# A transformer layer with a mixture of experts: the first expert weights become the stationary operand, in float16 parts

## Chip, core and metric

The kernel runs on one core of a Trainium2 chip (trn2). The metric is the device time of one execution in microseconds, as the median of several runs. In what follows PE is the matrix engine TensorE (PEld its weight loads, PEldq instructions of its sequencer), DVE the vector engine, ACT the scalar engine, POOL is GpSimd and SP the engine that issues most DMAs.

## What is computed

The layer has two halves. For `x` of 2 x 1024 tokens of 128 values, all float32:

```
x = layernorm(x + attention(x))          # 16 heads of 64, output projection and bias
mixed = x @ wqkv.T                       # 3 x 8 numbers a token: q, k, v over the experts
logits = softmax(q[:, None] * k[None, :]) @ v
top 2 experts of 8 per token, scores = softmax of their two logits
for each (token, chosen expert e):
    a, g = split(x @ w1[e].T, 2)         # w1[e]: 2*352 x 128
    out = (silu(a) * g) @ w2[e].T * score   # w2[e]: 128 x 352
x = layernorm(x + sum of the two out)
```

## The kernel before

**Layout.** The work has two parts. `attention` does the heads in 16 pairs of 16 steps each (eight pairs for each batch of 1024 tokens). `mixture` does the expert part. The routing of batch 0 (its layer norm, mixing, top two, ranks) is spread over the steps of pairs 9 to 15 by the table `FRONT_WORK`, with small jobs of PE in `FRONT_JOBS`; a job uses the one PSUM bank `misc`, and the queue of jobs is counted by `s_misc` (PE) and `s_used` (who reads it). The routing of batch 1 is done at the start of `mixture` and in the first nine iterations of its loop (`LATE_WORK`).

**Sorted tokens.** Each token appears twice, once for each chosen expert. Its row (128 values, where it belongs, its weight) is sent by an indirect DMA of POOL (L1315, `send_rows`, 16 of them a batch, each of 128 rows) to its place in a list in HBM that is sorted by expert. The list of a batch is 23 blocks of 128 rows (`NBB`), each block belonging to one expert, whose number stands in `owner_i`. SP fetches the blocks (`fetch_block`), block i + 23 only once block i has gone home.

**The loop over 46 blocks.** Every engine runs its own copy of the loop, in its own order, and they meet by semaphores. For block i:

- PE loads the owner into a register (L1221), makes the hidden products `hidden(i)`: `x_hi` and `x_lo` (128 tokens, transposed, split in two parts in the 4-byte type float32r) are the stationary operand, and the weights of the owner move, 352 columns of `a` and 352 of `g`, three products each (L1182 to L1184: high x high, high x low, low x high). The weights are sliced with the register, `w1_hi[:, bass.ds(owner_of, 1), o:o + F]`.
- PE turns the tokens of block i + 2 (L1173), turns the hidden values of block i - 1 in three transposes (L1192, `turn_hidden`), and makes the down projection of block i - 2 (L1206, `down`: three float32 products, which run as six passes, against slices of `w2` by the register).
- ACT makes the silu of `a` (L1274), the high part of the tokens of block i + 2 (L1268), and weighs the result of block i - 2 into one of 16 buffers `yb` (L1280), waiting from block 16 on until the buffer has been scattered.
- DVE copies the turned hidden values of block i - 1 out of PSUM (L1408, L1409), gates (`silu * g`, L1402), makes the low part of the tokens (L1396), and then a piece of routing for batch 1 (`LATE_WORK`), or of the final layer norm of batch 0 (`final_part`, from iteration 31 on: 11 parts, one an iteration).
- POOL scatters each weighted block home (L1332), an indirect DMA into HBM. Ahead of its loop stand both `send_rows(0)` and `send_rows(1)`; the second waits for the routing of batch 1, done in the loop's step 7.

Ahead of the loop ACT rounds the eight experts' first weights to their high parts (L1233) and DVE makes the low parts (L1346). After the loop SP gathers the rows of batch 1 (`fetch_home`), and DVE and ACT normalise and store them.

Of the kernel before, what the change touches and what calls it, by code (L numbers as in the profile page):

```python
# [13 lines left out]
P = 128  # L14
# [31 lines left out]
FRONT_JOBS = {(10, 15): ("turnx", 0), (11, 15): ("turnx", 1), (12, 15): ("mix", 0), (14, 15): ("rank", 0)}  # L46
# [21 lines left out]
LATE_RANK = 4  # L68
FRONT_SCALAR = {(13, 9): "products", (14, 4): "logits"}
# [5 lines left out]
F_CHUNKS = [(0, 128), (128, 128), (256, 96)]  # L75
# [48 lines left out]
class Front:  # L124

    def __init__(self, nc, ctx, y, v):
# [10 lines left out]
        self.pv = first_values[:, end:end + 2 * TB * E * E].bitcast(F32).rearrange("p (t e f) -> p t e f", e=E, f=E)  # L137
        self.stats = sb("stats", [P, T, 6], F32)
# [299 lines left out]
def attention(nc, io, mem):  # L438
# [3 lines left out]
    with ExitStack() as ctx:  # L442
# [121 lines left out]
        def _(pe):  # L564
# [154 lines left out]
            for pp in range(PAIRS):  # L719
                par = pp % 2  # L720
                jobs, job = jobs_of(pp), first_job(pp)
                for s in range(PCH):
# [7 lines left out]
                    if s in jobs:  # L730
                        kind, k, number = jobs[s]
                        j = job + number
                        if kind == "turn":
                            turn_output(1 - par, k, j, 4 * pp)
                        if kind == "add":
                            project_output(1 - par, j, 16 * pp)
                        if kind == "maxima":
                            turn_maxima(k, j, PCH * pp + (16 if k else 24))
                        if kind == "project":
                            pe.wait_ge(s_used, j)  # L740
                            project(pp + 2, k, misc[:]).then_inc(s_misc, 1)
                        if kind == "values":
                            pe.wait_ge(s_used, j)
                            values_of(value, misc[:]).then_inc(s_misc, 1)
                            value += 1
                        if kind == "turnx":
                            turn_tokens(k, j)
                        if kind == "mix":
                            pe.wait_ge(f.s_wg, 16)
                            pe.wait_ge(s_used, j)  # L750
                            front_mix(nc, f, misc, range(TB)).then_inc(s_misc, 1)
                        if kind == "rank":
# [158 lines left out]
        def _(dve):  # L911
# [43 lines left out]
            def take_front(kind, half, job):  # L955
# [3 lines left out]
                if kind == "mix":  # L959
                    nc.vector.tensor_copy(f.mixed[:].rearrange("p t c -> p (t c)"),  # L960
                                          misc[:, 0:TB * 3 * E]).then_inc(s_used, 1)
                if kind == "rank":
                    nc.vector.tensor_copy(f.ranked[:], misc[:, 0:TB * E + E]).then_inc(s_used, 1)
# [53 lines left out]
            for pp in range(PAIRS):  # L1017
                par = pp % 2
                jobs, job = jobs_of(pp), first_job(pp)
                for s in range(PCH):  # L1020
# [21 lines left out]
                    if kind in ("turnx", "mix", "rank"):  # L1042
                        take_front(kind, k, job + number)
                    front_at(nc, dve, "vector", f, pp, s)
                late = jobs.get(PCH - 1, (None, 0, 0))
# [4 lines left out]
def mixture(nc, io, mem):  # L1050
# [3 lines left out]
    FINAL = NBB + 8  # L1054
    PARTS = 8 + REFINED

    with ExitStack() as ctx:  # L1057
# [6 lines left out]
        w1_hi = mem["flat"][:, TB * H * VW:][:, 0:4 * E * F].bitcast(F32R).rearrange(  # L1064
            "p (e f) -> p e f", e=E)
        w1_lo = sb("w1_lo", [P, E, 2 * F], F32R)
        w2 = sb("w2", [P, E, 3, D], F32)
        xb = sb("xb", [P, NBB, ROW], F32)
        x_hi = sb("x_hi", [P, 2, P], F32R)
        x_lo = sb("x_lo", [P, 2, P], F32R)  # L1070
        silu = sb("silu", [P, 2, F], F32)
        he = sb("he", [P, 2, F], F32)
        heT = sb("heT", [P, 2, 3 * P], F32)
# [5 lines left out]
        a_of = lambda i: bank[:, 0 if i % 2 == 0 else 6, 0:F]  # L1079
        g_of = lambda i: bank[:, 1 if i % 2 == 0 else 7, 0:F]  # L1080
        x_of = lambda i: bank[:, 2 + i % 2, 0:P]
        heT_bank, y_bank, rank_bank = bank[:, 4, 0:3 * P], bank[:, 5, 0:D], bank[:, 5, 2 * D:2 * D + TB * E + E]
# [12 lines left out]
        s_xt, s_xhi, s_xlo, s_h, s_silu = (sem(n) for n in ("s_xt", "s_xhi", "s_xlo", "s_h", "s_silu"))  # L1095
        s_he, s_het, s_heT, s_ymm, s_yb = (sem(n) for n in ("s_he", "s_het", "s_heT", "s_ymm", "s_yb"))
# [5 lines left out]
        def _(sp):  # L1102
            for e in range(E):
                sp.dma_start(w2[:, e, 0:2, :], io["w2T"][e:e + 1, 0:2 * P, :].rearrange(
                    "o (c p) h -> p (o c) h", p=P)).then_inc(s_w2, 16)
                sp.dma_start(w2[0:F - 2 * P, e, 2, :], io["w2T"][e:e + 1, 2 * P:F, :].rearrange(
# [37 lines left out]
        def _(pe):  # L1144
# [30 lines left out]
            def hidden(i, owner_of):  # L1175
# [3 lines left out]
                for out, o in ((a_of(i), 0), (g_of(i), F)):  # L1179
                    w_hi = w1_hi[:, bass.ds(owner_of, 1), o:o + F].rearrange("p e f -> p (e f)")  # L1180
                    w_lo = w1_lo[:, bass.ds(owner_of, 1), o:o + F].rearrange("p e f -> p (e f)")
                    nc.tensor.matmul(out, x_hi[:, i % 2, :], w_hi, start=True, stop=False)  # L1182
                    nc.tensor.matmul(out, x_hi[:, i % 2, :], w_lo, start=False, stop=False)  # L1183
                    mm = nc.tensor.matmul(out, x_lo[:, i % 2, :], w_hi, start=False, stop=True)  # L1184
                mm.then_inc(s_h, 1)

            def turn_hidden(i):
                pe.wait_ge(s_he, i + 1)
                if i >= 1:
                    pe.wait_ge(s_heT, i)  # L1190
                for c, (off, n) in enumerate(F_CHUNKS):
                    tr = nc.tensor.transpose(heT_bank[0:n, c * P:(c + 1) * P], he[:, i % 2, off:off + n], mem["ident"][:])  # L1192
                tr.then_inc(s_het, 1)

            def down(i, owner_of):
                if i >= 1:
                    pe.wait_ge(s_yb, i)
                if i == LATE_RANK:
                    f.wait_part(pe, 1, "count", 0)
                    front_rank(nc, f, rank_bank).then_inc(s_rank, 1)  # L1200
                pe.wait_ge(s_heT, i + 1)
                if i == LATE_RANK:
                    pe.wait_ge(s_ranked, 1)
                for c, (off, n) in enumerate(F_CHUNKS):
                    w = w2[0:n, bass.ds(owner_of, 1), c, :].rearrange("p e d -> p (e d)")
                    mm = nc.tensor.matmul(y_bank, heT[0:n, i % 2, c * P:(c + 1) * P], w, start=(c == 0),  # L1206
# [10 lines left out]
            for i in range(B * NBB + 2):  # L1217
# [7 lines left out]
                if 1 <= i < B * NBB + 1:  # L1225
                    turn_hidden(i - 1)
                if i >= 2:
                    down(i - 2, owners[i - 2])

        @block.scalar  # L1230
        def _(act):
            def high_weights(e):
                nc.scalar.copy(w1_hi[:, e, :], w1[:, e, :]).then_inc(s_whi, 1)  # L1233

            act.wait_ge(f.s_w1, 16 * E)
            high_weights(0)
# [27 lines left out]
            def take_block(i):  # L1264
# [3 lines left out]
                nc.scalar.copy(x_hi[:, i % 2, :], x_of(i)).then_inc(s_xhi, 1)  # L1268

            def silus(i):  # L1270
                act.wait_ge(s_h, i + 1)
                if i >= 2:
                    act.wait_ge(s_he, i - 1)
                nc.scalar.activation(silu[:, i % 2, :], a_of(i), ACT.Silu).then_inc(s_silu, 1)  # L1274

            def weigh(i):
# [3 lines left out]
                nc.scalar.activation(yb[:, i % YB, :], y_bank, ACT.Copy,  # L1280
# [9 lines left out]
            for i in range(B * NBB + 2):  # L1290
# [4 lines left out]
                if i >= 2:  # L1295
                    weigh(i - 2)
                if FINAL + PARTS <= i < FINAL + PARTS + TB // 2:
                    apply_norm(2 * (i - FINAL - PARTS))
                    apply_norm(2 * (i - FINAL - PARTS) + 1)
# [11 lines left out]
        def _(pool):  # L1311
# [25 lines left out]
        def _(dve):  # L1337
# [56 lines left out]
            def split_block(i):  # L1394
                dve.wait_ge(s_xhi, i + 1)
                nc.vector.tensor_tensor(x_lo[:, i % 2, :], x_of(i), x_hi[:, i % 2, :], ALU.subtract).then_inc(s_xlo, 1)  # L1396

            def gated(i):
                dve.wait_ge(s_silu, i + 1)
                if i >= 2:  # L1400
                    dve.wait_ge(s_het, i - 1)
# [31 lines left out]
            for i in range(B * NBB + 1):  # L1433
                if i >= 1:
                    take_hidden(i - 1)
                if i < B * NBB:
                    gated(i)
# [6 lines left out]
                if FINAL <= i < FINAL + PARTS:  # L1444
                    final_part(0, i - FINAL)
# [61 lines left out]
```

## Time and profile before

| | us |
|---|---|
| median of 3 runs (849.13 to 851.08) | 850.44 |
| the profiled execution | 850.34 |
| its span in the profile | 848.6 |

| engine | busy us in the span | share |
|---|---|---|
| PE | 764.9 | 90% |
| PEld | 525.9 | 62% |
| DVE | 537.9 | 63% |
| ACT | 683.6 | 81% |
| POOL | 677.9 | 80% |

The granted clock of PE over the span was 0.967 of its 2.4 GHz. The profile is one execution. Matmuls are pipelined: their records overlap, so the distance between two starts, and not the duration, is what one costs in a stream. A record of the sequencer shows how long the instruction itself ran; what it costs the sequencer is the distance to the next one. Attention fills the span up to about 689 us, the expert loop's first block begins at about 720 us.

### The profile page before, as it was taken

To read this page: it belongs to the slowest core of one execution; us is meant where nothing else is said; L and a number is where in the kernel's file an instruction comes from. 1 tells how busy PE (TensorE), PEld (TensorE's weight loads), DVE (VectorE), ACT (ScalarE), POOL (GpSimd) and SP (SyncE) were. 2 spreads that over 40 slices of the span, in tenths; PEclk is the share of its full clock that TensorE was granted. 3 is DMA by queue.
4 is the path that set the end of the run, shared out by engine and by line. 5 is a ranking of instruction groups with operands and counts; after the bars stand their busy time and mean duration, and the time that the engine had idled before them with its cause. 6 is when DMAs were issued, how large, how long until landed. Compare 5 with 4: busy or idle time off the path is not lost. (4 is left out here: it accounts for less than half of the span.)

```text
span 848.6 us, 22271 instructions
## 1 busy us (share of the span) xinstructions
PE 764.9 (90%) x9183; PEld 525.9 (62%) x9183; DVE 537.9 (63%) x906; ACT 683.6 (81%) x844; POOL 677.9 (80%) x438
## 2 busy tenths in 40 slices
PE   2899999999999999999999999999989853999891
PEld 0346565656565666666666566676657543899890
DVE  6857666666666666667676666766765145765573
ACT  3899999999999898999999899989988954344352
POOL 5789888878888888889898998888999975077741
PEclk9999999999999999999999999999999985999996
DMA  5603047303030303031121213040300031213312
GB/s 177 152 2 70 11 117 109 77 5 79 2 80 2 79 2 79 11 71 37 44 65 50 64 52 96 18 110 6 79 2 5 2 88 54 52 53 93 103 41 87
DMA packets 43138, 49.30 MB, mean 58 GB/s; under 512 B 6785, under 2 KB 27655, under 8 KB 42912
## 3 DMA queue, kind: packets, MB, share of 16 engines
q1 hardware_dynamic: 39872, 43.31, 21.1%
q0 software_dynamic: 2496, 4.24, 1.5%
q8 instruction: 75, 1.23, 0.6%
q10 hardware_dynamic: 672, 0.33, 0.2%
q14 instruction: 23, 0.19, 0.1%
HBM read 14.28 MB, written 9.25 MB: 28 GB/s over the span
## 5 line engine op out<-in xcount | busy, mean ns | idle before, releaser
L862 POOL TENSOR_TENSOR pl<-p,ph 128x1024 f16<-128x1024 f32 x256 | 541.4, 2132 | 74.0 <-ACT ph L765 73.6
L916 DVE TENSOR_REDUCE mx<-mps 128x1 f32<-128x1024 f32 x249 | 304.2, 1222 | 133.4 <-PE mps L600 130.8
L764 ACT ACTIVATE p<-sps,escale 128x1024 f32<-128x1024 f32 x256 | 286.2, 1118 | 49.6 <-PE sps L580 43.7
L765 ACT ACTIVATE ph<-sps,escale 128x1024 f16<-128x1024 f32 x256 | 284.7, 1112 | 0.0
L675 PE MATMUL pair_bank<-v,ph 128*128 128x65 f16 x2048 | 215.3, 193 | 10.1 <-POOL pl L862 8.2
L675 PEld LDWEIGHTS pair_bank<-v,ph 128*128 128x128 f16 x2048 | 190.8, 97 | 47.7 <-POOL pl L862 17.2
L677 PE MATMUL pair_bank<-v,ph 128*128 128x64 f16 x2048 | 214.9, 195 | 0.0
L679 PE MATMUL pair_bank<-v,pl 128*128 128x65 f16 x2048 | 214.5, 192 | 0.0
L677 PEld LDWEIGHTS pair_bank<-v,ph 128*128 128x128 f16 x2048 | 190.4, 97 | 28.3 <-issue 0.3
L579 PE MATMUL sps<-q_hh,k_hl 128*128 128x512 f16 x512 | 195.1, 381 | 1.8 <-ACT ph L765 1.4
L580 PE MATMUL sps<-q_lm,k_h 65*128 65x512 f16 x512 | 195.8, 382 | 0.0
L679 PEld LDWEIGHTS pair_bank<-v,pl 128*128 128x128 f16 x2048 | 190.1, 99 | 0.0
L600 PE MATMUL mps<-k_hl,q_hh 128*128 128x512 f16 x498 | 149.0, 381 | 4.7 <-DVE mx L916 4.5
L579 PEld LDWEIGHTS sps<-q_hh,k_hl 128*128 128x128 f16 x512 | 50.5, 99 | 62.5 <-issue 2.5
L580 PEld LDWEIGHTS sps<-q_lm,k_h 65*128 65x128 f16 x512 | 50.3, 98 | 60.4 <-issue 1.3
L1332 POOL DMA_INDIRECT home<-yb,xb x46 | 45.7, 994 | 25.1 <-ACT yb L1280 16.0
L1315 POOL DMA_INDIRECT sorted<-rows,where_i x32 | 35.2, 1101 | 38.1 <-DVE where_i L396 26.4
L600 PEld LDWEIGHTS mps<-k_hl,q_hh 128*128 128x128 f16 x498 | 41.8, 98 | 28.5 <-DVE mx L916 7.6
L1274 ACT ACTIVATE silu<-bank 128x352 f32<-128x352 f32 x46 | 21.3, 464 | 30.3 <-PE bank L1184 30.3
L945 DVE TENSOR_TENSOR y<-pair_bank,y 128x512 f32<-128x512 f32 x30 | 20.7, 690 | 37.2 <-PE pair_bank L657 37.2
L1280 ACT ACTIVATE yb<-bank,xb 128x128 f32<-128x128 f32 x46 | 16.9, 368 | 31.7 <-PE bank L1206 29.1
L1206 PE MATMUL bank<-w,heT 128*128 (+1 forms) x276 | 39.3, 279 | 2.2 <-ACT yb L1280 1.6
(256 smaller groups left out, 960.8 us busy)
## 6 DMA issues: line engine op xcount, KB each, us to landing
q_hh<-hi SPq DMA_DIRECT2D x60, 128.0 KB, 2.3
q_lm<-lo SPq DMA_DIRECT2D x30, 128.0 KB, 2.4
k_h<-hi SPq DMA_DIRECT2D x30, 128.0 KB, 2.5
k_hl<-hi SPq DMA_DIRECT2D x29, 128.0 KB, 2.4
k_hl<-lo SPq DMA_DIRECT2D x29, 128.0 KB, 2.5
sorted<-pad SPq DMA_DIRECT2D x1, 2990.0 KB, 18.7
xb<-sorted SPq DMA_DIRECT2D x46, 65.0 KB, 2.0
v<-in_w1T SPq DMA_DIRECT2D x8, 352.0 KB, 3.8
```

What stands on the lines that cost most here:

```text
L579: nc.tensor.matmul(out, k_hl[:, par, a, k], q_hh[:, par, a, q], start=True, stop=False)
L580: mm = nc.tensor.matmul(out, k_h1[0:HD + 1, par, a, k], q_lm[0:HD + 1, par, a, q], start=False, stop=True)
L600: mm = nc.tensor.matmul(out[:, kh * 512:(kh + 1) * 512], q_hh[:, par, a, qt * P:(qt + 1) * P], k_hl[:, par, a, kh * 512:(kh + 1) * 512], s ...
L675: nc.tensor.matmul(O[:, q, :], ph[:, buf, w], vt[:, 0:HD + 1], start=(kk == 0 and kt == 0 and q == 0), stop=False, skip_group_check=True)
L677: nc.tensor.matmul(O[:, q, 0:HD], ph[:, buf, w], vt[:, HD + 1:VW], start=False, stop=False, skip_group_check=True)
L679: mm = nc.tensor.matmul(O[:, q, :], pl[:, buf, w], vt[:, 0:HD + 1], start=False, stop=(kk == CH // 2 - 1 and kt == 1 and q == 3), skip_gro ...
L764: nc.scalar.activation(p32[:, n % 4, :], sps[:, n % 2, :], ACT.Exp, bias=EXP_BIAS, scale=escale[:, 0:1])
L765: nc.scalar.activation(ph[:, n % 4, :], sps[:, n % 2, :], ACT.Exp, bias=EXP_BIAS, scale=escale[:, 0:1]).then_inc(s_exp, 1)
L862: nc.gpsimd.tensor_tensor(pl[:, n % 4, :], p32[:, n % 4, :], ph[:, n % 4, :], ALU.subtract).then_inc(s_subp, 1)
L916: nc.vector.tensor_reduce(mx[:, i // TB, i % TB:i % TB + 1], src, AX.X, ALU.max).then_inc(s_mx, 1)
L1206: mm = nc.tensor.matmul(y_bank, heT[0:n, i % 2, c * P:(c + 1) * P], w, start=(c == 0), stop=(c == len(F_CHUNKS) - 1))
L1332: nc.gpsimd.indirect_dma_start(io["home"][:, :], bass.IndirectOffsetOnAxis(xb[:, i % NBB, D:D + 1].bitcast(I32), 0), yb[:, i % YB, :], Non ...
```

## The change

Seven edits belong together.

1. The hidden products swap their operands. A 128-column slice of the owner's weights becomes the stationary operand and the tokens move (128 columns), for three chunks of `a` and three of `g`, three products each: 18 products with 18 weight loads. The parts of weights and tokens are float16. `F_CHUNKS` becomes 112, 112 and 128 hidden values; each load still takes 128 columns, so the chunks overlap in what they load.
2. The hidden values then lie with the hidden index on the partitions, as the down projection wants them: the three transposes and DVE's two copies go, and the loop is one iteration shorter (`down(i - 1)`). The two products have two semaphores (`s_a`, `s_h`), the result has two banks.
3. Float16 needs a scale: the highest absolute value of all first weights is found in attention's pairs 13 and 14, by eight reductions and one more of DVE (`TOP_AT`), two more jobs of PE (`w1turn`, `w1top`) and three small operations. Copies become scaled ones, low parts a `scalar_tensor_tensor`; silu and gating undo the scale.
4. `send_rows(1)` moves from ahead of POOL's loop into it, ahead of the scatter of block 5.
5. The final parts of batch 0 begin at iteration 35 (`FINAL = NBB + 12`) and are done two an iteration.
6. The rank products of batch 1 no longer make PE wait for their reader in the same iteration.
7. The loads of `w2` follow the new chunks.

```diff
-F_CHUNKS = [(0, 128), (128, 128), (256, 96)]
+F_CHUNKS = [(0, 112), (112, 112), (224, 128)]
+W1_TOP = 16384.0
+X_UNIT = 2048.0
+TOP_AT = {(13, 4): 0, (13, 6): 1, (13, 7): 2, (13, 9): 3, (13, 12): 4, (13, 14): 5, (14, 0): 6, (14, 2): 7}
...
+                    if (pp, s) in TOP_AT:
+                        e = TOP_AT[pp, s]
+                        dve.wait_ge(f.s_w1, 16 * E)
+                        nc.vector.tensor_reduce(f.w1_tops[:, e:e + 1], f.w1[:, e, :], AX.X, ALU.max,
+                                                apply_absolute_value=True).then_inc(f.s_w1_top, 1)
...
-                for out, o in ((a_of(i), 0), (g_of(i), F)):
-                    w_hi = w1_hi[:, bass.ds(owner_of, 1), o:o + F].rearrange("p e f -> p (e f)")
-                    w_lo = w1_lo[:, bass.ds(owner_of, 1), o:o + F].rearrange("p e f -> p (e f)")
-                    nc.tensor.matmul(out, x_hi[:, i % 2, :], w_hi, start=True, stop=False)
-                    nc.tensor.matmul(out, x_hi[:, i % 2, :], w_lo, start=False, stop=False)
-                    mm = nc.tensor.matmul(out, x_lo[:, i % 2, :], w_hi, start=False, stop=True)
-                mm.then_inc(s_h, 1)
-
-            def turn_hidden(i):
-                pe.wait_ge(s_he, i + 1)
-                if i >= 1:
-                    pe.wait_ge(s_heT, i)
-                for c, (off, n) in enumerate(F_CHUNKS):
-                    tr = nc.tensor.transpose(heT_bank[0:n, c * P:(c + 1) * P], he[:, i % 2, off:off + n], mem["ident"][:])
-                tr.then_inc(s_het, 1)
+                for out, o, done in ((a_of(i), 0, s_a), (g_of(i), F, s_h)):
+                    for c, (off, n) in enumerate(F_CHUNKS):
+                        w_hi = w1_hi[:, bass.ds(owner_of, 1), o + off:o + off + P].rearrange("p e f -> p (e f)")
+                        w_lo = w1_lo[:, bass.ds(owner_of, 1), o + off:o + off + P].rearrange("p e f -> p (e f)")
+                        part = out[:, c * P:(c + 1) * P]
+                        nc.tensor.matmul(part, w_hi, x_hi[:, i % 2, :], start=True, stop=False)
+                        nc.tensor.matmul(part, w_lo, x_hi[:, i % 2, :], start=False, stop=False)
+                        mm = nc.tensor.matmul(part, w_hi, x_lo[:, i % 2, :], start=False, stop=True)
+                    mm.then_inc(done, 1)
...
-                    mm = nc.tensor.matmul(y_bank, heT[0:n, i % 2, c * P:(c + 1) * P], w, start=(c == 0),
+                    mm = nc.tensor.matmul(y_of(i), he[0:n, i % 2, c * P:(c + 1) * P], w, start=(c == 0),
                                           stop=(c == len(F_CHUNKS) - 1))
...
-                nc.scalar.copy(w1_hi[:, e, :], w1[:, e, :]).then_inc(s_whi, 1)
+                nc.scalar.activation(w1_hi[:, e, :], w1[:, e, :], ACT.Copy, scale=f.w1_scale[:, 0:1]).then_inc(s_whi, 1)
...
-            pool.wait_ge(s_ids, 2)
-            pool.wait_ge(s_rows1, 4)
-            f.wait_part(pool, 1, "weight", 0)
-            f.wait_part(pool, 1, "where", 1)
-            send_rows(1)
             for i in range(B * NBB):
+                if i == LATE_SEND:
+                    pool.wait_ge(s_ids, 2)
+                    pool.wait_ge(s_rows1, 4)
+                    f.wait_part(pool, 1, "weight", 0)
+                    f.wait_part(pool, 1, "where", 1)
+                    send_rows(1)
...
-                nc.vector.tensor_tensor(w1_lo[:, e, :], w1[:, e, :], w1_hi[:, e, :], ALU.subtract).then_inc(s_wlo, 1)
+                nc.vector.scalar_tensor_tensor(out=w1_lo[:, e, :], in0=w1[:, e, :], scalar=f.w1_scale[:, 0:1],
+                                               in1=w1_hi[:, e, :], op0=ALU.mult, op1=ALU.subtract).then_inc(s_wlo, 1)
...
-                nc.vector.tensor_tensor(he[:, i % 2, :], silu[:, i % 2, :], g_of(i), ALU.mult).then_inc(s_he, 1)
-
-            def take_hidden(i):
-                dve.wait_ge(s_het, i + 1)
                 if i >= 2:
                     dve.wait_ge(s_ymm, i - 1)
-                nc.vector.tensor_copy(heT[:, i % 2, 0:2 * P], heT_bank[:, 0:2 * P])
-                nc.vector.tensor_copy(heT[0:F - 2 * P, i % 2, 2 * P:], heT_bank[0:F - 2 * P, 2 * P:]).then_inc(s_heT, 1)
+                nc.vector.scalar_tensor_tensor(out=he[:, i % 2, :], in0=g_of(i), scalar=f.h_unit[:, 0:1],
+                                               in1=silu[:, i % 2, :], op0=ALU.mult, op1=ALU.mult).then_inc(s_he, 1)
```

## Rows read from the trace of the kernel before

**Rows 1.** Busy time of each engine by stretch, windows view, with the columns' names.

```profile
core 0: us, PE busy (x) PEld busy (x) DVE busy (x) ACT busy (x) POOL busy (x), PEclk, DMA share, GB/s
740.00:760.00 20.00, 20.00 (x151) 19.62 (x150) 13.09 (x45) 9.26 (x28) 13.87 (x15) 1.00 0.15 48
580.00:600.00 20.00, 20.00 (x280) 12.73 (x278) 15.71 (x21) 19.68 (x23) 19.35 (x11) 1.00 0.13 30
720.00:724.00 4.00, 3.95 (x14) 3.82 (x15) 1.30 (x6) 1.68 (x3) 0.00 (x0) 0.50 0.50 111
```

**Rows 2.** Timeline of PE, one block: start, duration, line, count.

```profile
768.25 0.27 PE L1173 MATMUL bank<-ident,xb 128*128 128x128 f32 x1
768.36 0.49 PE L1192 MATMUL bank<-ident,he 128*128 128x128 f32 x3
768.68 0.83 PE L1206 MATMUL bank<-w,heT 128*128 x6
769.27 0.41 PE L1182 MATMUL bank<-v,x_hi 128*128 x1
...
770.32 0.27 PE L1173 MATMUL bank<-ident,xb 128*128 128x128 f32 x1
```

**Rows 3.** PE sequencer's own instructions: duration min/median/max, first to last start.

```profile
L1221 PEldq TENSOR_LOAD <-owner_i x46: 296/301/487, 719.1 to 824.1; - x46
...
L1182 PEldq FUSED_REGOPS  x92: 46/56/60, 719.9 to 825.3; - x92
...
L1183 PEldq FUSED_REGOPS  x92: 42/44/46, 720.1 to 825.4; - x92
...
L1206 PEldq FUSED_REGOPS  x138: 46/46/46, 725.8 to 829.8; - x138
```

**Rows 4.** The same view at the loop's start, 719.9 to 721.6 us.

```profile
L1182 PEldq FUSED_REGOPS  x2: 51/56/60, 719.9 to 720.2; - x2
...
L1172 PEldq EVENT_SEMAPHORE  x1: 51/51/51, 720.4 to 720.4; - x1
...
L1221 PEldq TENSOR_LOAD <-owner_i x1: 309/309/309, 720.6 to 720.6; - x1
...
L1182 PEldq FUSED_REGOPS  x2: 46/53/60, 721.3 to 721.6; - x2
```

**Rows 5.** Timeline of PE in attention: 24 value products and what follows.

```profile
400.58 0.19 PE L675 MATMUL pair_bank<-v,ph 128*128 128x65 f16 x1
...
401.31 0.63 PE L642 MATMUL pair_bank<-ident,ao 128*128 128x128 f32 x4
```

**Rows 6.** Timeline of ACT: the last weighing.

```profile
830.58 0.37 ACT L1280 ACTIVATE yb<-bank,xb 128x128 f32<-128x128 f32 x1 [1.11 <-PE bank L1206]
```

**Rows 7.** Waits from 718 to 848 us: total, times, longest.

```profile
DVE y L1416 <- DMA back<-home: 12.5, 2, 8.4
...
PE bank L1192 <- DVE he L1402: 4.0, 3, 3.4
...
ACT yb L1280 <- DMA home<-yb,xb: 2.6, 1, 2.6
```

**Rows 8.** Timeline of POOL: row sends of both batches and first home scatters.

```profile
700.79 3.67 POOL L1315 DMA_INDIRECT sorted<-rows,where_i  x1 [0.30 <-issue]
704.76 0.96 POOL L1315 DMA_INDIRECT sorted<-rows,where_i  x1 [0.30 <-issue]
...
741.87 0.98 POOL L1315 DMA_INDIRECT sorted<-rows,where_i  x1 [26.43 <-DVE where_i L396]
...
762.13 1.00 POOL L1332 DMA_INDIRECT home<-yb,xb  x1 [0.30 <-issue]
```

**Rows 9.** Groups by line, 760 to 849 us: busy us, mean ns of one.

```profile
L1402 DVE TENSOR_TENSOR he<-silu,bank 128x352 f32<-128x352 f32 x29 | 14.7, 507 | 0.7 <-ACT silu L1274 0.7
```

**Rows 10.** Groups by line, 580 to 600 us, with idle before and its releaser.

```profile
L916 DVE TENSOR_REDUCE mx<-mps 128x1 f32<-128x1024 f32 x9 | 11.0, 1220 | 5.2 <-PE mps L600 5.2
```

**Rows 11.** Windows view, 25 to 30 us, columns as in rows 1.

```profile
25.00:30.00 5.00, 3.60 (x16) 1.42 (x16) 4.64 (x6) 5.00 (x10) 1.19 (x2) 1.00 0.90 224
```

More of the change, by code:

```diff
@@ L68 @@
 LATE_RANK = 4
+LATE_SEND = 5
 FRONT_SCALAR = {(13, 9): "products", (14, 4): "logits"}
@@ L751, in _ @@
                             front_mix(nc, f, misc, range(TB)).then_inc(s_misc, 1)
+                        if kind == "w1turn":
+                            pe.wait_ge(f.s_w1_top, E + 1)
+                            pe.wait_ge(s_used, j)
+                            nc.tensor.transpose(misc[0:1, 0:P], f.w1_top[:], mem["ident"][:]).then_inc(s_misc, 1)
+                        if kind == "w1top":
+                            pe.wait_ge(f.s_const, FRONT_CONSTANTS)
+                            pe.wait_ge(s_used, j)
+                            nc.tensor.matmul(misc[:, 0:1], f.ones[0:1, :], f.w1_highest[:], start=True,
+                                             stop=True).then_inc(s_misc, 1)
                         if kind == "rank":
@@ L1041, in _ @@
                         value += 1
-                    if kind in ("turnx", "mix", "rank"):
+                    if kind in ("turnx", "mix", "rank", "w1turn", "w1top"):
                         take_front(kind, k, job + number)
                     front_at(nc, dve, "vector", f, pp, s)
+                    if (pp, s) in TOP_AT:
[3 more added lines that the diff above has]
+                                                apply_absolute_value=True).then_inc(f.s_w1_top, 1)
+                        if e == E - 1:
+                            dve.wait_ge(f.s_w1_top, E)
+                            nc.vector.tensor_reduce(f.w1_top[:], f.w1_tops[:], AX.X, ALU.max).then_inc(f.s_w1_top, 1)
                 late = jobs.get(PCH - 1, (None, 0, 0))
@@ L1063, in mixture @@
         w1 = f.w1
-        w1_hi = mem["flat"][:, TB * H * VW:][:, 0:4 * E * F].bitcast(F32R).rearrange(
-            "p (e f) -> p e f", e=E)
-        w1_lo = sb("w1_lo", [P, E, 2 * F], F32R)
+        w1_hi = mem["flat"][:, TB * H * VW:][:, 0:2 * E * F].rearrange("p (e f) -> p e f", e=E)
+        w1_lo = sb("w1_lo", [P, E, 2 * F], F16)
         w2 = sb("w2", [P, E, 3, D], F32)
         xb = sb("xb", [P, NBB, ROW], F32)
[L1069 to L1073, printed above, removed]
+        x_hi = sb("x_hi", [P, 2, P], F16)
+        x_lo = sb("x_lo", [P, 2, P], F16)
+        silu = sb("silu", [P, 2, 3 * P], F32)
+        he = sb("he", [P, 2, 3 * P], F32)
         yb = sb("yb", [P, YB, D], F32)
@@ L1216, in _ @@
             owners = {}
-            for i in range(B * NBB + 2):
+            for i in range(B * NBB + 1):
                 if i == NBB:
@@ L1224, in _ @@
                     turn_block(i + 2)
[L1225 to L1228, printed above, removed]
+                if i >= 1:
+                    down(i - 1, owners[i - 1])
         @block.scalar
@@ L1289, in _ @@
             take_block(1)
-            for i in range(B * NBB + 2):
+            for i in range(B * NBB + 1):
                 if i < B * NBB:
@@ L1294, in _ @@
                     take_block(i + 2)
[L1295 to L1299, printed above, removed]
+                if i >= 1:
+                    weigh(i - 1)
+                done = FINAL + len(FINAL_AT)
+                if done <= i < done + TB // 2:
+                    apply_norm(2 * (i - done))
+                    apply_norm(2 * (i - done) + 1)
             for k in (2, 3):
@@ L1432, in _ @@
             split_block(1)
[L1433 to L1437, printed above, removed]
+            for i in range(B * NBB):
+                gated(i)
                 if i + 2 < B * NBB:
@@ L1443, in _ @@
                     part(kind, k)
-                if FINAL <= i < FINAL + PARTS:
-                    final_part(0, i - FINAL)
+                if FINAL <= i < FINAL + len(FINAL_AT):
+                    for step in FINAL_AT[i - FINAL]:
+                        final_part(0, step)
             for k in (2, 3):
```

63 lines of the change are left out of this document (42 added, 21 removed).

## The prediction

> **What bounds the kernel now.** I read the busy times by stretch first [rows 1]. Up to 700 us the chip does attention, of which the change touches little; from 700 us on the mixture runs, and there, from 740 to 760 us, PE is busy for all 20.00 us while DVE, ACT and POOL are busy for 13.09, 9.26 and 13.87. So I take one block of the expert loop apart in PE's timeline [rows 2]: the block's turn starts at 768.25 and the next one's at 770.32, 2.07 us later. Of these, 0.11 are the turn of the tokens (L1173), 0.32 the three turns of the hidden values (L1192), 0.59 the six passes of the down projection (L1206), 1.05 the six wide products (L1182 to L1184). No gap is left: PE's array bounds a block.
>
> The second bound is close and the busy times don't show it. PE's sequencer also runs instructions of its own, rows marked PEldq [rows 3]: for each block it loads the owner (TENSOR_LOAD, 301 ns, then a register operation and an assertion), and for each *different* slice of the weights that is indexed by the owner it runs one FUSED_REGOPS that works out the address. L1182 has 92 of them (two per block: `w_hi` at 0 and at F), L1183 has 92 (`w_lo`, likewise), L1184 none (it uses `w_hi` again), L1206 138 (three chunks of `w2`). So slices of the same tensor with another offset don't share one. Their 42 to 60 ns are not what they cost. At the loop's start, where the sequencer runs ahead of the array and isn't held up by it [rows 4], the four address operations of block 0 begin at 719.9 and the wait behind them (L1172) at 720.4: 0.125 us each, with the load and product that follow each of them, and L1184's besides, inside that slot. The owner's load of block 1 begins at 720.6 and its first address operation at 721.3: about 0.74 us. A block of before thus costs the sequencer 0.74 + 7 x 0.125 = 1.61, and four standalone waits of the kind of L1172 at about 0.1 to 0.125 each (there are a few more in some blocks): about 2.0 us, just below the array's 2.07.
>
> **The change part by part, on the array.** Hidden products: six of 352 columns (1.05) become eighteen of 128 columns in float16 with a 128x128 stationary part each. The nearest row is attention's value products [rows 5]: 24 float16 products of 65 (or 64) columns, each with its own 128x128 weight load, start between 400.58 and 401.31, 30 ns apart, which is 65 columns at 2.4 GHz (27 ns) and 3 more; loads are hidden. For 128 columns that gives 53 + 3 = 56 ns, 18 x 56 = 1.01 us. The upper bound is the fp32 pass of 128 columns in L1192, 0.107 [rows 2], 1.92 us. I take 1.01, because type and stationary shape are the same. The three turns go (-0.32), and with them two DVE copies; the down projection (0.59 to 0.67 with its start) and the token turn (0.11) stay. Array: about 1.79 us a block, -0.28.
>
> **On the sequencer.** The first weights are now sliced at six offsets (0, 112, 224 and F more), for `w1_hi` and for `w1_lo`: 12 different slices, used 18 times, where there were 4. The down projection keeps 3. By the counts of [rows 3] that is 15 address operations a block. The wait for the turned hidden values goes. Sum: owner's load 0.74 + 12 x 0.125 = 1.50 + 3 x 0.125 = 0.375 + two standalone waits 0.23 = **2.85 us** a block, over the array's 1.79. Weight loads and products ride inside the slots, one or two pairs of 56 ns in each. Even at 0.107 a pair the array needs 2.8 us and stays below. So the loop changes its bound from array to sequencer, and a block becomes 0.78 us dearer than the 2.07 of now.
>
> **The loop as a whole.** Now it runs from the owner's first load at 719.1 [rows 3] to the end of the last weighing at 830.95 [rows 6]: 111.9 us for 46 blocks. 46 x 2.07 is 95.2; the rest, 16.7, is the filling, whose first 4 us are at half clock [rows 1], the drain, and stalls. The stalls [rows 7] are waits of PE for DVE (4.0, longest 3.4), behind DVE's wait for the first batch's gathered rows (12.5 in two, of which 8.4 is the tail's and 4.1 this one), and ACT's wait for a buffer of `yb` that had not gone home (2.6). Both come from POOL: the second batch's 16 row sends start at 741.87 and the first home scatter waits until 762.13 [rows 8], behind 20 us of queue. After the change the sends stand in the loop after five scatters. The sends again start near 743, since they wait for the same `where` of step 7; what is queued behind their wait on POOL is the scatter of block 5, and on it hangs the reuse of `yb` sixteen blocks later. In 20 us the loop makes 7 blocks, and 16 buffers hold them; scatters at 1.3 us (1.00 and 0.30 of idle) then catch up with blocks at 2.85, and the final steps start at iteration 35 instead of 31. So all these stalls go: the gain of moving the sends is real, but it is inside the sum below. The fetches of blocks 23 on need the sends by about 780 and get them by 766.
>
> After: block 0 without a down projection 2.5; 44 iterations x 2.85 = 125.4; block 45 up to its last product 2.25; then the product's drain, the gating (0.507 us for 352 columns [rows 9], 0.55 for 384), the down projection and the weighing, together 2.2. That is 132.4 from 719.1, or 851.5, against 830.95: +20.5. The rank products and waits around blocks 4 and 23 add 0.5. The tail (17.65 us from there to the end of the span) is unchanged: its scatter, gather, statistics and stores are the same.
>
> **Ahead of the loop.** Eight maxima over 704 columns on DVE, 0.84 each by 1.22 for 1024 [rows 10], fall into steps of pairs 13 and 14 where DVE sat idle for 5.2 of 20 us before its maxima, and ACT (19.68) and POOL (19.35) are the fuller engines [rows 1]. The cover is that idle time; without it they would cost up to 8 x 0.84 = 6.7. Since some fall into fuller steps I take +0.5, between 0 and +2. Two tiny PE jobs go into free slots. The casts of the weights become scaled ones in float16, seven on ACT and DVE each: at 0.1 more apiece 0.7 us, ahead of a loop whose start hangs on the row sends of batch 0, not on them. One of these sends took 3.67 us beside four `w_lo` subtractions of DVE, where others took 0.96 [rows 8]; with the new form that can stay or go, 0 to -2.7; I take 0, as both forms read two tensors of SBUF. Sum: +20.5 +0.5 +0.5 = +21.5, less 0.5 for the two missing turns and the closer last scatters: **+21.0 us**. The profiled run had a span of 848.6 and took 850.34, which is 0.1 from the median 850.44. Forecast 850.34 + 21.0 = **871.3 us**.
>
> **Rivals.** *The address operations cost nothing on the end* (other side, faster): if the sequencer could run ahead so far that they hide, or if it overlapped them, the array bounds at 1.79: 46 x 1.79 = 82.3 and 5 for filling and drain, 87.3 against 111.9, so 826 us. For it: busy PE looks like the bound today, and the queue takes work ahead. Against it: [rows 4] were taken while the array was behind, and show 0.125 all the same; being ahead doesn't help where the mean rate is too low. It decides from under 0.055 us a slot (1.79 less 0.97, over 15). Chance 0.07. *Fewer operations than 12*: if hi and lo or neighbouring chunks shared one, 6 instead of 12: 2.10 a block, 96.6 + 5, so about 842. The counts speak against it [rows 3]. Chance 0.05. *The array slower than its rows*: with the operations hidden, and each pair of a load and a 128-column product dearer than 56 ns. At the 0.107 of L1192 it would be 2.70 a block, 124 + 5, 867.5. Against it stand 24 such pairs at 30 ns [rows 5]. Chance 0.03. The Trainium skill, TensorE: Matmul & The Clock Gate, section Back-to-back issue gap, states about 81 ns for a sustained pair at 128 columns; by it, as an estimate, the eighteen would take 1.46 us, the array 2.24 and this rival would end near 847, while the sequencer's 2.85 would still stand above it. The row, at half the columns, doesn't bear out a cost of the load [rows 5]. *The clock falls*: the array would be busy for 1.79 of 2.85 us, 63%, in many small gaps. A stretch with PE busy for 3.60 of 5 us had the full clock, 1.00 of 2.4 GHz [rows 11], and the half clock of 720 to 724 us, with PE busy for 3.95 of 4 us, gave way to the full one [rows 1]. At half clock a block needs 3.5 us of array, which makes PE full again; I reckon with half the blocks at it, 3.2 a block, +16: 887. Chance 0.11. *Main case* 0.74.
>
> **Range and chances.** The main case alone spans 866 to 877: 15 slots at 0.120 to 0.130 are +-3.5, the send -2.7, attention +1.5. To leave out no more than 2 in 10 the range must take in most of the clock's case: 866 to 888. Differences within 0.2% (1.7 us) are about what a measurement of this kernel can't tell from none. Faster: the hidden operations, the fewer ones and a little of the third, 0.14; same 0.02; slower 0.84.
>
> **What would show it.** In the profile after: 552 FUSED_REGOPS of the hidden products (12 x 46) and 0.125 us between them; owner loads 2.85 us apart; products of 128 columns in pairs 56 ns apart, with short gaps between the pairs; no wait of PE on DVE or of ACT on home scatters in the loop; the last weighing at 851 to 852. The prediction is wrong if there are fewer such operations, if they are packed closer than 0.1 us, or if the granted clock drops between 740 and 840.

## The result and the profile after

| | before | after |
|---|---|---|
| median us | 850.61 (849.13 to 851.45, 8 runs) | 878.23 (876.81 to 878.61, 8 runs) |
| profiled span us | 848.6 | 875.9 |
| PE busy us | 764.9 | 788.6 |

The ratio is 1.0324 with a 95% interval from 1.0312 to 1.0335: slower by 27.6 us, where the forecast said 21.0. Two single executions in the sets below, one of the kernel before at 1589 us and one with early sends at 4319 us, are slow ones and are in no ratio.

The prediction took the loop as the place of everything, so the first thing to read is where the loop begins and ends. These are the sequencer's own instructions of PE by line (duration min/median/max in ns, first and last start). L1254 is the owner's load, L1222 and L1223 are the high and the low slices of the first weights, L1239 the down projection; they answer to [rows 3]:

```profile
L1254 PEldq TENSOR_LOAD <-owner_i x46: 297/302/602, 719.2 to 853.2; - x46
...
L1222 PEldq FUSED_REGOPS  x276: 46/46/60, 720.1 to 855.3; - x138
...
L1223 PEldq FUSED_REGOPS  x276: 42/46/46, 720.2 to 855.4; - x138
...
L1239 PEldq FUSED_REGOPS  x138: 46/46/46, 724.2 to 856.9; - x138
```

The loop begins at 719.2 (719.1 before), and 276 + 276 = 552 address operations are there, 12 a block, as the prediction counted. The owner loads go from 719.2 to 853.2, so a block takes 134.0 / 45 = 2.98 us, against (824.1 - 719.1) / 45 = 2.33 before. The timeline of ACT ends the loop; it answers to [rows 6]:

```profile
857.71 0.37 ACT L1312 ACTIVATE yb<-bank,xb 128x128 f32<-128x128 f32 x1 [0.62 <-PE bank L1239]
```

The last weighing ends at 858.08, against 830.95: 27.1 us later, with a span longer by 27.3. So all of it lies between 719 and 858 us, nothing ahead of the loop and nothing in the tail (17.8 us against 17.65). In the windows view (columns as in [rows 1]), 740 to 760 us:

```profile
740.00:760.00 20.00, 18.03 (x170) 14.16 (x169) 6.93 (x22) 8.31 (x20) 12.14 (x13) 1.00 0.13 43
```

PE is still busy for 18.03 of 20 us by this view, at the full clock, and everything else is less busy than before. By the busy time alone one would say that PE's array is still the bound. The timeline of PE shows that it isn't (start, duration, then what it waited for):

```profile
770.26 0.23 PE L1222 MATMUL bank<-x_hi,v 128*128 128x128 f16 x1 [0.21 <-issue]
770.38 0.23 PE L1223 MATMUL bank<-x_hi,w_lo 128*128 128x128 f16 x1
770.44 0.22 PE L1224 MATMUL bank<-x_lo,v 128*128 128x128 f16 x1
770.50 0.23 PE L1222 MATMUL bank<-x_hi,v 128*128 128x128 f16 x1
770.63 0.23 PE L1223 MATMUL bank<-x_hi,w_lo 128*128 128x128 f16 x1
...
771.50 0.23 PE L1222 MATMUL bank<-x_hi,v 128*128 128x128 f16 x1
771.80 0.23 PE L1223 MATMUL bank<-x_hi,w_lo 128*128 128x128 f16 x1
771.86 0.22 PE L1224 MATMUL bank<-x_lo,v 128*128 128x128 f16 x1
```

A product of L1222 or L1223 comes 0.12 us after the one ahead of it where an address operation stands between, and 0.06 where another product fills the slot: three products in 0.24 us, which is two slots of the sequencer. The records overlap (each is 0.22 long), so no idle time shows between them, and the busy sum hides most of the starvation: the array waits for its next instruction while it still counts as busy. Once in a while a slot is much longer, 771.50 to 771.80 here. This becomes the missing part of the forecast, below.

The waits from 718 to 876 us (total, times, longest), to be held against [rows 7]:

```profile
DVE he L1439 <- PE bank L1224: 82.8, 45, 2.5
POOL home L1366 <- ACT yb L1312: 70.7, 31, 10.8
...
PEld bank L1222 <- issue: 20.3, 46, 0.9
...
DVE y L1447 <- DMA back<-home: 8.3, 1, 8.3
...
PE bank L1222 <- DVE x_lo L1431: 2.0, 7, 0.6
...
PE bank L1222 <- DVE he L1439: 0.4, 2, 0.2
```

Every engine waits for PE; PE's weight loads wait once a block for "issue", 0.44 us in the mean; the first product of a block follows the owner's load, so this is that load as the array sees it. The waits of before (PE for DVE 3.4 in one, ACT for a home scatter 2.6) are gone, and DVE's wait for gathered rows is left once, in the tail.

### The profile page after: what moved, and what is told of

It reads as the page before. It is cut to its first block and busy times, and to the rows that moved or that the text cites. A ratio compares the mean times of both kernels' runs of the same rounds, so it can differ in the third digit from the quotient of the medians.

```text
span 875.9 us, 23316 instructions
## 1 busy us (share of the span) xinstructions
PE 788.6 (90%) x9600; PEld 526.5 (60%) x9600; DVE 526.0 (60%) x827; ACT 695.3 (79%) x844; POOL 676.5 (77%) x438
## 5 line engine op out<-in xcount | busy, mean ns | idle before, releaser
L1439 DVE SCALAR_TENSOR_TENSOR he<-bank,h_unit,silu 128x384 f32<-128x384 f32 x46 | 28.4, 618 | 82.8 <-PE bank L1224 82.8
L1222 PE MATMUL bank<-x_hi,v 128*128 128x128 f16 x276 | 63.5, 230 | 11.6 <-issue 9.1
L1223 PE MATMUL bank<-x_hi,w_lo 128*128 128x128 f16 x276 | 63.5, 230 | 0.3
L1224 PE MATMUL bank<-x_lo,v 128*128 128x128 f16 x276 | 61.3, 222 | 0.0
L1306 ACT ACTIVATE silu<-bank,h_unit 128x384 f32<-128x384 f32 x46 | 26.7, 581 | 33.7 <-PE bank L1224 33.6
```

The costliest lines, as they stand in the source:

```text
L1222: nc.tensor.matmul(part, w_hi, x_hi[:, i % 2, :], start=True, stop=False)
L1223: nc.tensor.matmul(part, w_lo, x_hi[:, i % 2, :], start=False, stop=False)
```

## The experiments

The sequencer is the part of PE that goes through its instructions in order; the address operations, semaphore waits and register loads, rows marked PEldq, are its own. A slot below is the distance from one such instruction of its own to the next. The theory, S below: PE's sequencer is the bound, at about 0.125 us for each instruction of its own, and the 12 address operations are why. The rival, A: the eighteen narrow products themselves, or what they wait for. Medians and ratios are against runs of the kernel before on the same chip, whose own medians were 850.4 (first four experiments), 852.0 (next four) and 850.7 us (last three).

**No address operation, and half of them.** Two kernels with the same products, whose first weights are taken at an expert that is fixed when the program is built: for both halves, and for the second half alone.

```diff
-w_hi = w1_hi[:, bass.ds(owner_of, 1), o + off:o + off + P].rearrange("p e f -> p (e f)")
-w_lo = w1_lo[:, bass.ds(owner_of, 1), o + off:o + off + P].rearrange("p e f -> p (e f)")
+w_hi = w1_hi[:, i % E:i % E + 1, o + off:o + off + P].rearrange("p e f -> p (e f)")
+w_lo = w1_lo[:, i % E:i % E + 1, o + off:o + off + P].rearrange("p e f -> p (e f)")
```

> The changed kernel, but the slices of the first weights are taken at a fixed expert (block number modulo 8), not at the owner loaded for the block: same 18 products of the same shapes, but not one address op of L1222 and L1223 is left (12 per block gone). The output is not the layer's. Theory S (PE's sequencer sets the block, 0.125 us per address op): the sequencer is left with some 1.35 us per block, so the array's own time decides, 18 products x 0.062 us + a turn 0.11 + down 0.67 = 1.9 us, and 45 blocks shrink from 2.98 to 1.9 us: 878.2 - 49 = 829 us, between 825 and 836. Theory A (the many narrow products themselves, or what they wait for, set it): within 3 us of 878.

> The changed kernel with only the second half (the gate's three chunks) at a fixed expert: 6 of the 12 address ops per block are gone. The output is not the layer's. Theory S: the block loses 6 x 0.125 = 0.75 us and still has the sequencer as its bound (2.98 - 0.75 = 2.23 against 1.9 of the array): 878.2 - 45 x 0.75 = 844.5 us, between 842 and 847. If waits or narrow products set the block: within 3 us of 878. If the saving saturated: nearer 855 than 845.

Measured: 830.8 us (ratio 0.9755, 0.9733 to 0.9777) without any, and 843.34 (0.9899, 0.9877 to 0.9921) with half. The second lost 34.9 us against the changed kernel for 6 x 46 = 276 operations, 0.126 us each. Its timeline of PE shows both regimes in one block, the owner's half first (L1223 to L1225 here are the three products):

```profile
770.32 0.23 PE L1223 MATMUL bank<-x_hi,v 128*128 128x128 f16 x1
770.44 0.23 PE L1224 MATMUL bank<-x_hi,w_lo 128*128 128x128 f16 x1
770.51 0.22 PE L1225 MATMUL bank<-x_lo,v 128*128 128x128 f16 x1
...
771.06 0.22 PE L1223 MATMUL bank<-x_hi,v 128*128 128x128 f16 x1
771.12 0.22 PE L1224 MATMUL bank<-x_hi,w_lo 128*128 128x128 f16 x1
...
771.56 0.28 PE L1211 MATMUL bank<-ident,xb 128*128 128x128 f32 x1
```

Nine products take 0.74 us with the register and 0.50 without. The block as a whole gains more, 2.98 to 2.25 us between owner loads in the median, which is six slots: the sequencer has no work of its own in the second half and is that much earlier at the next block's owner load. In the kernel with none the array is full (timeline of PE):

```profile
744.91 0.22 PE L1222 MATMUL bank<-x_hi,v 128*128 128x128 f16 x1
744.97 0.22 PE L1223 MATMUL bank<-x_hi,w_lo 128*128 128x128 f16 x1
...
745.86 0.22 PE L1224 MATMUL bank<-x_lo,v 128*128 128x128 f16 x1
745.91 0.28 PE L1211 MATMUL bank<-ident,xb 128*128 128x128 f32 x1
746.03 0.83 PE L1239 MATMUL bank<-w,he 112*128 x6
746.70 0.22 PE L1222 MATMUL bank<-x_hi,v 128*128 128x128 f16 x1
748.49 0.22 PE L1222 MATMUL bank<-x_hi,v 128*128 128x128 f16 x1
```

Eighteen products in 1.00 us, 56 ns each, and a block in 1.79 (746.70 to 748.49), where the prediction had 1.01 and 1.79 for the array. A falls. The 81 ns for a sustained pair at 128 columns of the Trainium skill (TensorE: Matmul & The Clock Gate, Back-to-back issue gap) isn't borne out by these runs of 18 pairs; by it, as an estimate, a block would have taken 2.24 us.

**The sequencer's bound in the kernel before.** It was said to stand at 2.0 us under the array's 2.07. Two more address operations push it over:

```diff
-mm = nc.tensor.matmul(out, x_lo[:, i % 2, :], w_hi, start=False, stop=True)
+w_hj = w1_hi[:, bass.ds(owner_of, 1), abs(o - 4):abs(o - 4) + F].rearrange("p e f -> p (e f)")
+mm = nc.tensor.matmul(out, x_lo[:, i % 2, :], w_hj, start=False, stop=True)
```

> The kernel before with two address ops more per block and nothing else: the third product of each half takes its weights from a slice shifted by 4 columns, so it needs an address of its own (6 ops for six products in place of 4). The output is not the layer's. Theory S, with the sequencer at about 2.0 us per block and the array at 2.07: 2.25 against 2.07, so up to 0.18 us on each of the blocks that do not wait for another engine, some 40 of them: 850.6 + 7, between 854 and 861. If address ops are hidden under the array even there: 850.6 within 1 us.

Measured: 851.49 (ratio 1.0006, 0.9993 to 1.0020), no difference. Taken by the total, the expectation failed. But the distance of owner loads, block by block, has a median of 2.30 us here and 2.12 before: +0.18, as expected. What gave it back are the stalls. The waits of this kernel, 718 to 848 us:

```profile
POOL sorted L1316 <- DVE where_i L396: 27.1, 1, 27.1
POOL home L1333 <- ACT yb L1281: 17.0, 16, 1.4
...
DVE y L1417 <- DMA back<-home: 9.0, 2, 8.4
...
PEld bank L1193 <- DVE he L1403: 0.7, 1, 0.7
```

ACT's wait for a home scatter (2.6 before) is not in the list, PE's for DVE is 0.5 in place of 4.0 (0.7 in place of 4.8 for its weight loads), and DVE's for the gathered rows 9.0 with 8.4 of them in the tail, where before it had 4.1 in the loop [rows 7]. The distances of the owner loads show the same. In the kernel before three stand out, 3.89, 4.09 and 6.03 us (blocks 6, 19 and 33); here only the 3.89 of block 6 is left. A loop that is slower by 0.18 us a block no longer runs into POOL's backlog. The kernel before had some 7 us of stalls in it, which a slower pace takes up for nothing.

**The late sends alone.** The same slack, from the other side: the kernel before with edit 4 and nothing else.

```diff
-            pool.wait_ge(s_ids, 2)
-            ...
-            send_rows(1)
             for i in range(B * NBB):
+                if i == 5:
+                    pool.wait_ge(s_ids, 2)
+                    ...
+                    send_rows(1)
```

> The kernel before with one of the edits alone: the second batch's rows are sent from inside the loop, ahead of block 5's home scatter, not ahead of the loop. Theory of the prediction: ACT's wait for the home scatters (2.6 us) and PE's waits for DVE behind it go: 850.6 - 3 to - 6, so 844.5 to 848. Rival: the 16 buffers of yb hide the late scatters anyway, or the same wait returns in the second batch: 850.6 within 1 us.

Measured: 843.1 (ratio 0.9905, 0.9879 to 0.9930). That is -7.3 us, more than expected: with the waits for home scatters goes DVE's for the gathered rows too. Of the three long distances of owner loads it too has only the 3.89. Its waits, 718 to 828 us, have no ACT wait on a scatter, and of PE's:

```profile
PEld bank L1192 <- DVE he L1403: 1.3, 2, 0.7
PE bank L1192 <- DVE he L1403: 0.8, 2, 0.5
```

And the other way round, the changed kernel with the sends ahead of the loop again:

> The changed kernel with the second batch's rows sent ahead of the loop again, as before. The order costs POOL nothing in itself; it holds the first home scatters until DVE has the second batch's places and the 16 sends are out. At 2.98 us a block that is some 760 us, block 13 or 14, and the 16 buffers of yb reach to block 16: no stall, 878.2 within 1 us. Rival: the late sends are worth in this kernel what they are worth in the one before (7.3 us): 885.5.

Measured: 878.45 (ratio 1.0320, 1.0277 to 1.0362). No difference from 878.23 and its 1.0324, though POOL waits long with all its scatters behind it:

```profile
POOL sorted L1348 <- DVE where_i L408: 28.6, 1, 28.6
```

So the same edit is worth 7.3 us at 2.12 us a block and nothing at 2.98. One thing is mixed in: the changed kernel also begins the final parts of the first batch at iteration 35 and not 31 (edit 5), which by itself could keep DVE's wait for the gathered rows away. The run with two more address operations has them at 31 and shows that the pace alone is enough there. Edit 5 and edit 6 have no run of their own.

Against the kernel before with late sends the change costs 878.2 - 843.1 = 35.1 us. The measured 27.6 is less by those 7.3 (and rounding), because the slower loop swallowed stalls that the kernel before still pays for. The kernel at a fixed expert splits the 35.1: its 830.8 us lie 12.3 under the 843.1, about what the faster array gives, and the address operations of the first weights cost 47.4.

**What else the sequencer does.** If it is the bound, then its other instructions count as well, the owner's load and the waits.

```diff
-owners[i] = pe.value_load(f.owner_i[0:1, i:i + 1], min_val=0, max_val=E - 1)
+if i % NBB % 4 == 0:
+    n = min(4, NBB - i % NBB)
+    _, got = nc.values_load_multi_w_load_instructions(f.owner_i[0:1, i:i + n], engines=[pe.engine],
+        min_val=0, max_val=E - 1, skip_runtime_bounds_check_because="owner_i is clamped")
+    owners.update(zip(range(i, i + n), got))
```

> The changed kernel, whose owners are loaded four at a time into registers of their own and without the bounds assertion (12 loads in place of 46; the owners are clamped where they are made). Theory S: load to register op 0.357, to assertion 0.209, to the next wait 0.076 us, so 0.64 us go from each of 46 blocks and some 0.4 us come back in each of 12: -25 us, 878.2 - 25 = 853, between 850 and 857, with a block of about 2.35 us where nothing is loaded. Theory that only address ops count, or that the load is hidden under the products still queued: 878 within 2 us.

```diff
 def hidden(i, owner_of):
+    pe.wait_ge(s_w2, 16 * 2 * E)
+    pe.wait_ge(s_wlo, E)
+    pe.wait_ge(s_mixed, 1)
+    pe.wait_ge(s_mixmm, 1)
     pe.wait_ge(s_xlo, i + 1)
```

> The changed kernel with four waits more per block, on semaphores that have long had their value, which make two semaphore instructions more on PE's sequencer. Theory S in its wide form (every instruction of the sequencer takes a slot of about 0.125 us, whatever it does): 46 x 0.25 = +11.5, so 889 to 891. Narrow form (only register arithmetic and loads cost): 878 within 1.5 us.

Measured: 855.14 with a load for four blocks (-23.1 us), 887.06 with two semaphore instructions more (+8.8 us for 92, 0.096 each). The second lies under its range of 889 to 891, but far from the narrow form's 878: an unneeded wait costs, though less than an address. In the trace each of the added waits stands 0.106 us after the instruction before it, with no product in between, which would make +9.8 us; an address operation has its 0.124 whether one pair of weight load and product stands in its slot (high to low) or two (low to high). So each of these instructions of the sequencer takes a slot, and up to two pairs add nothing to it. The first fell 2 us short, and the view of the load's line says why (first batch's loads, then the second's):

```profile
L1256 PEldq TENSOR_LOAD <-owner_i x3: 331/335/349, 738.1 to 757.5; - x3
...
L1256 PEldq TENSOR_LOAD <-owner_i x6: 764/1002/1059, 775.1 to 826.8; - x6
```

The second batch's owners begin at element 23 of a list of 4-byte integers, so its groups of four don't begin at a multiple of 16 bytes of the list. With the groups cut at multiples of four (`if i % NBB == 0 or i % 4 == 0: n = min(4 - i % 4, NBB - i % NBB)`):

> The changed kernel with four owners to a load, as in e7, but cut so that each load of four begins at a multiple of four owners (in e7 the second batch's loads began at owner 23, 27 and so on, and took 1.06 us each, against 0.39 us for those at 0, 4, 8, 12, 16). Theory L (a load of four is one access only where it begins at a multiple of 16 bytes, else four): five loads fall from 1.06 to 0.39, so -3.4 us, and one more short one: 855.1 - 3 = 852, between 851 and 853. Rival: the second batch's loads are long for another reason (the transfers then under way): 855.1 within 1 us.

Measured: 853.09, with these loads in the second batch:

```profile
L1256 PEldq TENSOR_LOAD <-owner_i x7: 313/332/598, 775.5 to 826.6; - x7
```

The duration of a load of four is 0.33 us where it begins at a multiple of 16 bytes and about 1.0 where it doesn't; the rival, other transfers under way, falls, since both are from the same stretch of time. The 0.598 is the last load, of two owners, and a load of three at element 20 took 0.81: these shorter groups are as dear as loads one by one, aligned or not. The total fell by 2.0 and not by 3.4, with a spread of runs of 3.7 us; only the durations of the loads are certain.

**A version that beats both.** The kernel before needs the late sends, and its sequencer stands close under the array. So, with the late sends, the owner loads in fours, first at element 23 and so on:

> The kernel before with the late sends (843.1 us) and the owners loaded four at a time without the assertion. Here the array, 2.07 us, is the bound and the sequencer has 2.0 us: with the load gone it has 1.4. Theory S: only what the sequencer's irregular slots add to the array's time can go, from the median block of 2.12 us towards 2.07: 0 to -2.3 us, so 841 to 843. If the load still stood on the path: nearer 843.1 - 25 = 818.

and then at multiples of four, beside the late sends alone on the same chip:

> The kernel before with the late sends and the same loads of four at multiples of four owners. In e8 the long loads took the sequencer of one block in four to 2.5 us, over the array's 2.07; with 0.39 us none is. Theory: median block 2.09 for all, so 1 to 2 us under the version with late sends alone: 841 to 842.5. Rival: the array's 2.07 us and the waits at the start and at the rank decide alone: no difference.

> The kernel before with the late sends alone, once more, beside the version with fewer owner loads on the same chip: 843.1 within 0.7 us.

Measured: 843.24 (ratio 0.9912, 0.9880 to 0.9943), 0.2 over its range; then 841.5 (0.9898, 0.9885 to 0.9912) against 843.87 (0.9920, 0.9906 to 0.9934), the latter 0.07 over its range. Where the array is the bound, taking 0.6 us a block from the sequencer brings 0 to 2.4 us, against 23 to 25 where the sequencer is. The last two intervals overlap, so the 2.4 us are likely and not certain. The traces lean the same way: from the last down product of one block to that of the next it is 2.08 us in the median, against 2.10 and 2.12 in the two traces with late sends alone, and behind the fourth none is over 2.3 us, while the version whose second batch loads from element 23 has 2.4 to 2.6 at every fourth block there. This version is 9 us under the kernel before and 37 under the changed one. Its PE is busy throughout, weight loads nearly so (windows view, columns as in [rows 1]), which by itself would prove little, as seen above:

```profile
760.00:780.00 20.00, 20.00 (x155) 19.70 (x154) 11.52 (x38) 9.50 (x29) 15.17 (x16) 1.00 0.38 102
```

## Why the prediction came out as it did

*The bound changes from the array to the sequencer.* Right, and shown: by the count of 552, by the spacing in the timeline, and by taking the operations away (0.126 us each over 276 of them).

*The array at 1.79 us.* Right, as the kernel at a fixed expert shows. 65 columns at 30 ns did scale to 128 at 56 ns.

*The sequencer at 2.85 us a block.* This is the term that was too small, and it accounts for nearly all of the miss: 2.98 measured. The start times of the sequencer's records, one by one, give the slots of an undisturbed block: from the owner's load to its register operation 0.357, to the assertion 0.209, to the next wait 0.077, to the first address operation 0.106, then 12 slots of 0.124, the waits' 0.126 and 0.106, and 3 x 0.124. The sum is 2.84, so the slots were priced right, from the few of [rows 4]. What [rows 4] could not show in 1.7 us are the irregular ones: on average two slots a block are longer, by 0.03 to 0.18 us (one near the end by 0.29), together some 0.13 us a block. The last weighing was to end at 851.5 and ended at 858.08, 6.6 us later. Of these, 6.1 lie between the first owner load and the last: forecast 2.5 for the first block and 44 x 2.85, 127.9 in all, measured 134.0. That is 0.135 a block, the irregular slots. Another 0.4 lie behind the last load (4.85 us against 4.45) and 0.1 ahead of the first. So the forecast came out in its range with the right mechanism and one term too small; slots of 0.120 to 0.130, the spread that it allowed itself, had no room for them.

*The stalls go.* Right that they are gone, but the reason was only half right. The prediction put it to the moved sends ("the gain of moving the sends is real, but it is inside the sum"). The slower pace alone does it, as the early sends in the changed kernel and the two more operations in the kernel before both show. The sum didn't suffer from it, because it was made block by block and took no stalls over from the time of before.

*Ahead of the loop +0.5.* Measured nothing: the loop begins 0.1 us later, though the eight maxima took 0.875 us each (0.84 forecast), between 583.5 and 618.8 us. DVE's idle time took them up. Nor does the +0.5 for the ranks show: the owner loads around blocks 4 and 23 are 2.9 to 3.1 us apart, like the others. The one long row send stayed (columns start, duration; the timeline of POOL), which answers to the 3.67 of [rows 8]:

```profile
701.94 4.20 POOL L1348 DMA_INDIRECT sorted<-rows,where_i  x1 [0.30 <-issue]
```

*Rivals.* The clock stayed at 1.00 from 740 to 860 us. The operations were neither hidden nor fewer, and the array was not slower than its rows. The first of them was priced at 826 us, and the kernel without address operations took 830.8. The second was priced at about 842, though its own sum (96.6 + 5 against 111.9) gives 840; the kernel with half the operations took 843.3, at 2.25 us a block and not 2.10.

*The gating* of 384 columns took 0.618 us and not 0.55; it is a product of three factors now, and whether that is why, no run tests. It isn't on the path: DVE waits 82.8 us for PE.

## What to carry to other kernels

Count what an engine's sequencer has to do beside what its array has to do: here each address worked out from a register and each wait costs PE's sequencer 0.10 to 0.13 us, as long as two products of 128 columns, the load of a register with its bounds assertion some 0.75, and an operand cut into narrower pieces multiplies the addresses while the array gets faster. Where an operand has to be indexed by a register, make it the one that is used in few, wide pieces. And measure the edits of a bundle one by one: one of these was worth 7 us by itself and nothing in the sum.

## What the runs showed that was not expected

- The irregular slots of PE's sequencer follow its instructions and not the time. The longest, 0.15 to 0.18 us over the usual, come back after some 252 records of PE (weight loads, products and the sequencer's own) in the changed kernel, most often 10.3 to 11.0 us apart. In the kernel with half the address operations they come after 236 to 252 records in seven of eleven cases, 8.0 to 8.7 us apart, and after 198 to 298 in the others. The smaller ones lie some 32 records apart in the changed kernel. The traces show what the long ones go with. The DMA view of the changed kernel from 719 to 853 us has, beside the data, transfers of kind instruction (packets, MB, share of 16 engines):

```profile
q8 instruction: 12, 0.20, 0.6%
```

  They are 12 packets of 16384 bytes, and by their start times each begins 0.9 to 1.6 us behind one of the 12 long slots between 729 and 847 us. In the kernel with half the operations it is again 12 for 12, 0.7 to 1.7 us behind, the exceptions in the count of records included. So a long slot goes with the bringing in of the next 16 KB of instructions. That it is its cause, and what the small ones are, no run tested.
- A sequencer's record is not its cost: 46 ns of record in a slot of 124. The Trainium skill (Perfetto Trace Analysis, Sequencer-only Instruction) says that the profile reports only the execution of such an instruction, not what lies around it; the trace agrees, with 46 against 124 ns for an address operation and 51 against 106 for a wait.
- A register load of four consecutive integers takes 0.33 us from a multiple of 16 bytes of their list and 1.0 us from elsewhere.
- A slower loop can be free: two more address operations a block made the median block 0.18 us longer, and the kernel no slower within 0.2%.
